# Turning the normed Q by DMA transposes instead of TensorE transposes

## The edit

The normed tile is split into a high and a low float16 half where it stands, in row layout (`q_hl`): ScalarE writes the high half, VectorE the low one. Each half is then turned into `qt` by one DMA transpose of 128x512 float16, issued from ScalarE's queue. TensorE's transposes go, and with them their PSUM banks. In VectorE's body the low half of the tile before moves ahead of the wait for the exponential; ScalarE's body has the high half and its transpose ahead of the exponential, and the low half's transpose behind it. ScalarE waits, before it writes a buffer of `q_hl` again, for the two transposes that read it. TensorE waits, ahead of `mix`, for all transposes but those of the last row tile, and ahead of the last row tile for those. ScalarE's tile loop of the stage is fully unrolled. Lines that only allocate buffers and semaphores are left out here.

```diff
@@ -786,10 +787,23 @@
             for u in range(2):
                 act.wait_ge(x1_st[u], 16 * NT // 2)
-            def q_turn(qh, t, u):
-                act.wait_ge(q_mm, NT * qh + t + 1)
-                act.activation(qt[0][:, 4 * qh:4 * qh + 4, ds(t * P, P)], ps[:, 6 + u, :].rearrange("p (k n) -> p k n", k=4),
-                               ACT.Copy, scale=Q_UP).then_inc(q_hi, 1)
+            def q_high(qh, t, u, n):
+                act.wait_ge(q_norm, NT * qh + t + 1)
+                if n is not None:
+                    act.wait_ge(qt_ld[u], 32 * n)
+                act.activation(q_hl[u][0][:, :], q_s[u][:, :], ACT.Copy, scale=Q_UP).then_inc(q_hi, 1)
+                act.wait_ge(q_hi, NT * qh + t + 1)
+                act.dma_start_transpose(qt[0][:, 4 * qh:4 * qh + 4, ds(t * P, P)], q_hl[u][0][:, :]).then_inc(qt_ld[u], 16)
+            def q_low_turn(qh, t, u):
+                act.wait_ge(q_lo, NT * qh + t + 1)
+                act.dma_start_transpose(qt[1][:, 4 * qh:4 * qh + 4, ds(t * P, P)], q_hl[u][1][:, :]).then_inc(qt_ld[u], 16)
+            def before(qh, t, i):
+                n = NT // 2 * qh + ((t - 1) // 2 if isinstance(t, int) else i)
+                return None if isinstance(n, int) and n == 0 else n
             for qh in range(2):
                 def q_body(t, u, i, s):
@@ -798,12 +812,13 @@
                     if i is not None and qh == 1:
                         for b in range(2):
                             pconv_act(act, 2 * i + s, b)
+                    done = (qh, t - 1, 1 - u) if not (isinstance(t, int) and t == 0) else (0, NT - 1, 1) if qh else None
+                    if done:
+                        q_high(*done, before(*((qh, t, i) if not (isinstance(t, int) and t == 0) else (0, NT, None))))
                     act.wait_ge(g_free, G_BASE[J_Q + qh] + t + 3)
                     act.activation(q_s[u][:, :], q_s[u][:, :], ACT.Exp, scale=1.0 / (X_UP * W_UP)).then_inc(q_exp, 1)
-                    if not (isinstance(t, int) and t == 0):
-                        q_turn(qh, t - 1, 1 - u)
-                    elif qh == 1:
-                        q_turn(0, NT - 1, 1)
+                    if done:
+                        q_low_turn(*done)
                     if i is not None and qh == 1:
                         c = 2 * i + s
                         for b in range(2):
@@ -812,7 +827,7 @@
                             act.activation(m_sb[0][:, ds(c, 1), b * HALF:(b + 1) * HALF], ps[:, b, :], ACT.Copy,
                                            scale=rks[:, ds(c, 1)]).then_inc(m_hi, 1)
-                tiles(act, q_body)
+                tiles(act, q_body, NT - 1)
             def mix_act(t, u, i, s):
                 n = turns(t, u, i, s)
@@ -835,7 +850,8 @@
                         act.wait_ge(lg_mm, t)
                     act.activation(xft[:, 4 * b:4 * b + 4, :], ps[:, 4 + b, :].rearrange("p (k n) -> p k n", k=4), ACT.Copy).then_inc(xft_ready, 1)
-            q_turn(1, NT - 1, 1)
+            q_high(1, NT - 1, 1, before(1, NT, None))
+            q_low_turn(1, NT - 1, 1)
             tiles(act, mix_act)
             act.wait_ge(wd_ready, 1)
             act.activation(wexp[:, :], wdiff[:, :], ACT.Exp).then_inc(we_ready, 1)
@@ -914,7 +930,7 @@
             pe.wait_ge(const_set, 20)
             pe.sem_inc(xt_done, 4)
             pe.sem_inc(g_free, 2)
-            for s_ in (gnn_free, x2_ready, qt_done):
+            for s_ in (gnn_free, x2_ready):
                 pe.sem_inc(s_, 2)
             def ranges_in():
@@ -1102,14 +1118,6 @@
                     split_mm(pe, [ps[:, b, :]], [ctxt[p][:, ds(c, 1), :] for p in range(2)],
                              [[w_proj[b][p][:, ds(c, 1), :] for p in range(2)]], True, True).then_inc(m_mm, 1)
-            def q_turn(g, u):
-
-                pe.wait_ge(q_norm, g + 1)
-                pe.wait_ge(qt_done, g + 1)
-                for k in range(4):
-                    mm = pe.transpose(ps[:, 6 + u, k * P:(k + 1) * P], q_s[u][:, k * P:(k + 1) * P], ident[:, :])
-                mm.then_inc(q_mm, 1)
-
             for qh in range(2):
                 pe.wait_ge(w_done, KD * (J_Q + qh + 1) + 2)
@@ -1119,16 +1127,14 @@
                     elif isinstance(t, int) and t == 1 and qh == 1:
                         pe.wait_ge(g_free, G_BASE[J_Q] + NT + 2)
                     gemm(J_Q + qh, t, u)
-                    if not (isinstance(t, int) and t == 0):
-                        q_turn(NT * qh + t - 1, 1 - u)
-                    elif qh == 1:
-                        q_turn(NT - 1, 1)
                     if i is not None and qh == 1:
                         project(2 * i + s)
                 tiles(pe, q_body)
             pe.wait_ge(m_done, 2 * KD + 2)
+            pe.wait_ge(qt_ld[0], 32 * NT)
+            pe.wait_ge(qt_ld[1], 32 * (NT - 1))
             def mix(t, u, part):
@@ -1159,10 +1165,9 @@
             def mix_body(t, u, i, s):
                 if isinstance(t, int) and t == NT - 1:
-                    pe.wait_ge(qt_done, 2 * NT + 2)
+                    pe.wait_ge(qt_ld[1], 32 * NT)
                 mix(t, u, slice(0, KD - 1))
                 if isinstance(t, int) and t == 0:
-                    q_turn(2 * NT - 1, 1)
                     pe.wait_ge(g_free, G_BASE[J_Q + 1] + NT + 2)
                 if not (isinstance(t, int) and t == 0):
                     route_turn(t - 1, 1 - u)
@@ -1543,11 +1548,9 @@
             for u in range(2):
                 dve.wait_ge(x1_st[u], 16 * NT // 2)
-            def q_turn(qh, t, u):
-                o = (slice(None), slice(4 * qh, 4 * qh + 4), ds(t * P, P))
+            def q_low(qh, t, u):
                 dve.wait_ge(q_hi, NT * qh + t + 1)
-                dve.scalar_tensor_tensor(qt[1][o], ps[:, 6 + u, :].rearrange("p (k n) -> p k n", k=4), Q_UP, qt[0][o],
-                                         ALU.mult, ALU.subtract).then_inc(qt_done, 1)
+                dve.scalar_tensor_tensor(q_hl[u][1][:, :], q_s[u][:, :], Q_UP, q_hl[u][0][:, :], ALU.mult, ALU.subtract).then_inc(q_lo, 1)
             for qh in range(2):
                 def q_body(t, u, i, s):
@@ -1564,14 +1567,14 @@
                     link(dve.tensor_reduce(qred[:, u, 0, :], q3, AX, ALU.max))
                     dve.tensor_tensor(s3, q3, qred[:, u, 0, :].to_broadcast([P, 8, 64]), ALU.subtract).then_inc(g_free, 1)
+                    if not (isinstance(t, int) and t == 0):
+                        q_low(qh, t - 1, 1 - u)
+                    elif qh == 1:
+                        q_low(0, NT - 1, 1)
                     dve.wait_ge(q_exp, NT * qh + t + 1)
                     link(dve.tensor_reduce(qred[:, u, 1, :], s3, AX, ALU.add))
                     link(dve.reciprocal(qred[:, u, 2, :], qred[:, u, 1, :]))
                     dve.tensor_tensor(s3, s3, qred[:, u, 2, :].to_broadcast([P, 8, 64]), ALU.mult).then_inc(q_norm, 1)
-                    if not (isinstance(t, int) and t == 0):
-                        q_turn(qh, t - 1, 1 - u)
-                    elif qh == 1:
-                        q_turn(0, NT - 1, 1)
                     if i is not None and qh == 1:
                         c = 2 * i + s
                         for b in range(2):
@@ -1628,7 +1631,7 @@
                 if not (isinstance(t, int) and t == 0):
                     top2(t - 1)
-            q_turn(1, NT - 1, 1)
+            q_low(1, NT - 1, 1)
             tiles(dve, mix)
             top2(NT - 1)
             dve.sem_inc(mask_ready, 1)
```

More of the change, by code:

```diff
@@ L187, in build @@
         qt = [at(f"qt{p}", 40 + 20 * p, [P, KD, NP], F16) for p in range(2)]
+        q_hl = [[at(f"q_hl{u}{p}", 180 + 2 * u + p, [P, HALF], F16) for p in range(2)] for u in range(2)]
         q_s = [at(f"q_s{u}", 168 + 2 * u, [P, HALF], F32) for u in range(2)]
@@ L243, in build @@
         ctx_mm = sem("ctx_mm"); ctx_hi = sem("ctx_hi"); ctx_done = sem("ctx_done")
-        q_exp = sem("q_exp"); q_norm = sem("q_norm"); q_mm = sem("q_mm"); q_hi = sem("q_hi"); qt_done = sem("qt_done")
+        q_exp = sem("q_exp"); q_norm = sem("q_norm"); q_hi = sem("q_hi"); q_lo = sem("q_lo"); qt_ld = [sem(f"qt_ld{u}") for u in range(2)]
         dve_q = sem("dve_q")
```

## The program it belongs to

```python
xn = layernorm(x)                                  # x: 1250 x 1024
x = x + gnn(xn) + mix(xn)                          # graph attention + linear attention
x = x + moe(layernorm(x))                          # 8 experts, top 2

# mix: 16 heads of 64
q, k, v = split(xn @ w_qkv.T)
q = softmax(q, axis=-1)                            # over the 64 columns of a head
k = softmax(k, axis=-2)                            # over the rows
context = einsum('bhnd,bhne->bhde', k, v)
attn = einsum('bhnd,bhde->bhne', q, context)
out = attn @ w_proj.T + b_proj
```

## The kernel as it stood

| What | Value |
|---|---|
| Median of the timed runs | 1286.85 us |
| Profiled execution: time, span | 1287.4 us, 1285.5 us |
| Busy share of the span: TensorE, VectorE, ScalarE, GpSimd | 93%, 62%, 30%, 14% |
| Chain that ended last: TensorE, VectorE | 81%, 11% |
| Q stage, 569 to 625 us: TensorE busy of 56.00 us | 52.79 us |
| Q stage, 625 to 689 us: TensorE, VectorE, ScalarE busy of 64.00 us | 64.00, 54.15, 27.78 us |
| Granted TensorE clock, 572 to 578, 578 to 584, 584 to 590 us | 0.91, 0.80, 1.00 |
| 256 KB weight load on SyncE's queue, issue to landing | 2.7 us median |

### Profiler output for the unedited kernel

One profiled execution on the slowest core, in us unless ns is written; L12 is line 12 of the kernel. 1 busy time (PEld: TensorE's weight loads), 2 busy tenths in 40 slices (PEclk: granted clock), 3 DMA queues, 4 the chain that ended last, 5 costly groups with the idle time before them and its releaser, 6 DMA issues.

```text
span 1285.5 us, 19896 instructions
## 1 busy us (share of the span) xinstructions
PE 1200.1 (93%) x6583; PEld 636.5 (50%) x6584; DVE 793.6 (62%) x1331; ACT 386.6 (30%) x583; POOL 177.8 (14%) x178
## 2 busy tenths in 40 slices
PE   5899999999998999999999999576999999999995
PEld 3444565566655544444544555453454454444442
DVE  5875576637753599947785555545765747647532
ACT  5432222212321123212343343315331432414210
POOL 2400000001000233300000000010221221212211
PEclk9999999989998999999999999768999999999998
DMA  6301121212120243321123454239847658565321
GB/s 232 121 25 57 47 67 55 66 33 72 48 70 29 74 143 123 111 86 41 46 69 115 164 163 147 95 112 393 299 165 273 225 156 312 189 234 163 104 79 50
DMA packets 62794, 162.45 MB, mean 126 GB/s; under 512 B 8571, under 2 KB 9387, under 8 KB 62737
## 3 DMA queue, kind: packets, MB, share of 16 engines
q1 hardware_dynamic: 48752, 113.71, 26.0%
q0 software_dynamic: 13984, 48.00, 10.7%
HBM read 129.28 MB, written 34.22 MB: 127 GB/s over the span
## 4 chain that ended last, share of the span: by engine, by line
PE 81%; DVE 11%; issue 3%; ACT 2%; DMA 2%; DVEq 1%; SPq 0%; POOL 0%; ACTq 0%; POOLq 0%
PE ps L290 24%; PE ps L291 23%; PE ps L293 23%; DVE ew L344 5%; PE ps L984 3%; PE ps L1201 1%; PE ps L1157 1%; DVE y_sb L1714 1%; PE ps L1149 1%; PE ps L1037 1%; PE ps L1110 1%; PE ps L1235 1%; PE ps L1209 1%; DVE stats L1295 1%; DVE xgt L1702 1%
## 5 line engine op out<-in xcount | busy, mean ns | idle before, releaser
L290 PE MATMUL ps<-w,xt 128*128 128x512 f16 x480 | 183.3, 382 | 0.0
L291 PE MATMUL ps<-w,xt 128*128 128x512 f16 x480 | 183.2, 382 | 0.0
L293 PE MATMUL ps<-w,xt 128*128 128x512 f16 x480 | 182.8, 381 | 0.0
L290 PE MATMUL ps<-ew,xgt 128*128 128x512 f16 x368 | 140.6, 382 | 0.0
L291 PE MATMUL ps<-ew,xgt 128*128 128x512 f16 x368 | 140.3, 381 | 0.0
L293 PE MATMUL ps<-ew,xgt 128*128 128x512 f16 x368 | 109.9, 380 | 0.0
L344 DVE SCALAR_TENSOR_TENSOR ew<-est,ew 128x1024 f16<-128x1024 f32 x88 | 102.1, 1220 | 9.3 <-ACT ew L339 9.1
L339 ACT ACTIVATE ew<-est 128x1024 f16<-128x1024 f32 x88 | 86.0, 1050 | 17.2 <-DMA est<-in_W 11.7
L1728 DVE SCALAR_TENSOR_TENSOR ga<-ps,eb 128x512 f32<-128x512 f32 x23 | 15.9, 689 | 109.6 <-PE ps L293 109.6
L868 ACT ACTIVATE ga<-ga 128x512 f32<-128x512 f32 x23 | 14.5, 630 | 214.8 <-DVE ga L1728 214.8
L293 PEld LDWEIGHTS ps<-w,xt 128*128 (+1 forms) x480 | 47.2, 98 | 57.6 <-issue 1.7
(11 more groups left out here) (271 smaller groups left out, 2243.1 us busy)
## 6 DMA issues: line engine op xcount, KB each, us to landing
est<-in_W1a SPq DMA_DIRECT2D x64, 256.0 KB, 8.0
est<-in_W1b SPq DMA_DIRECT2D x64, 256.0 KB, 8.9
est<-in_W SPq DMA_DIRECT2D x32, 512.0 KB
stage<-in_wqkv SPq DMA_DIRECT2D x48, 256.0 KB, 2.7
cnt<-cnt_scratch POOLq DMA_DIRECT2D x10, 640.0 KB, 4.8
cnt_scratch<-cnt_sb POOLq DMA_DIRECT2D x26, 240.0 KB, 2.6
x_in<-in_x SPq DMA_DIRECT2D x10, 512.0 KB, 4.1
x<-in_x SPq DMA_DIRECT2D x10, 512.0 KB, 3.2
```

The source lines that it names most:

```text
L290: pe.matmul(o, lhs[0], rhs[n][0], start=first, stop=False, skip_group_check=True)
L291: pe.matmul(o, lhs[0], rhs[n][1], start=False, stop=False, skip_group_check=True)
L293: mm = pe.matmul(o, lhs[1], rhs[n][0], start=False, stop=last, skip_group_check=True)
```

## Timing with the edit

The kernel needs nearly the same time, 0.18% more.

The changed kernel takes 1288.94 us (median of 20 runs, 1285.78 to 1291.05), the kernel before 1286.32 us (20 runs beside it, 1284.12 to 1288.96). The ratio is 1.0018, 95% interval 1.0011 to 1.0025: 2.6 us slower, where 3.3 us faster had been forecast.

The account below looks back on a forecast made before the run. TensorE was taken to bound the kernel where the change acts, busy for all of the second Q half. Sum: -8.8 - 3 + 5.5 + 1.5 + 1.5 = about -3.3 us, giving 1283.5 us, range 1277 to 1300.

Parts of the forecast that it names:

- Twenty times 0.44 us of TensorE's transposes: Q stage: the four transposes hold TensorE 0.44 us per tile; removing them for all 20 tiles saves 8.8 us.
- as full as TensorE: Second Q half: VectorE was taken to be as full as TensorE, its tile falling to about 6.2 us.
- The front: First Q tiles: TensorE's 3.21 us wait and about 1.2 us of low clock shrink; about 3 us comes back.
- ScalarE's waits: In the loops, ScalarE's waits were counted as another 1 to 2 us lost, entered as +1.5 us.
- three times 0.34: ScalarE's queue: a transposing issue was estimated at three times SyncE's plain issue of 0.34 us; ScalarE holds if near 1 us.
- wait of 0.70 us for the exponential: Second Q half: VectorE's low half fills the 0.70 us that it waited for the exponential.
- danger case: One transposing issue holds ScalarE 2 us or more: its tile exceeds 7.5 us, TensorE waits, kernel about 1300 us.
- The seam: Before the product with M, TensorE waits for both transposes of tile 8: some 5 to 6 us idle, entered as +5.5.
- The low clock behind the seam: After TensorE's idle time before the product with M: 1 to 2 us of low clock, entered as +1.5 us.

## Review

### Why the prediction was wrong

The main cause: at the seam between the Q products and the product with M, TensorE waits for the transposes of row tile 8 (of tiles 0 to 9), 10.57 us idle, and then runs 5.0 us at 1.2 GHz, which costs 2.4 us more. That eats the 9.8 us that the Q stage gained. The low transpose of tile 8 took 8.4 us to land, where the median of all is 2.8, because loads that SyncE starts at the same moment hold the DMA engines: from 679 to 683 us the loads had 99.3% of the engines' time and the transposes moved nothing.

With two plain copies in place of each transpose, the kernel stood 9.94 us at the seam and took 1290.79 us; with the wait for tile 8 moved from the start of the product with M to its row tile 2, that kernel took 1277.60 us, 0.7% under the kernel before. So with copies the wait at the seam alone decides between faster and slower. The same move in the kernel with transposes was not run; that it would gain there too is argued from the similar stand and time, not shown.

Point by point, as the prediction summed it:

- Twenty times 0.44 us of TensorE's transposes, -8.8 us. Right: the tiles were bound by TensorE, and the transposes left the chain. VectorE, which the prediction called as full as TensorE, was in fact busy 54.15 of 64.00 us in the second half before.
- The front, the first tiles of the stage, -3 us: right in kind and somewhat small. The first wait fell from 3.21 to 0.82 us, since the next product waits only for its bank, and the clock did not fall: before, eight matmuls had stood 0.43 us apart instead of 0.22, another 1.7 us.
- ScalarE's waits, +1.5 us: about 2.0 measured. A transposing issue takes 1.21 us, near the "three times 0.34" of the prediction. But it is ScalarE's hold ahead of the high half of M that reaches TensorE. VectorE lost its wait of 0.70 us for the exponential, as forecast, and got one of 0.47 us for that high half; seven of eight projections started about 0.26 us late, the other 0.13, and a tile of the second half took about 6.75 us, where the prediction had 6.5. With four plain copies in place of each transpose, which hold ScalarE 2.5 us, the kernel took 1313.04 us; the prediction's danger case, 2 us of issue and about 1300 us, was real, but the hold stayed below it.
- From the start of the first subtraction (572.58 us before, 569.81 after) to the end of the last Q product (689.12 and 676.53) the stage is 9.8 us shorter. Up to here the sum held: -8.8 - 3 + 1.5 = -10.3 (the last two of the 20 turns had stood behind this stretch).
- The seam, +5.5 us idle: this is the step that failed, with 10.57 measured. The place and the transpose waited for were named rightly (the low one of tile 8, issued behind tile 9's exponential), and so was its issue, 2.1 us behind the last Q product. Its landing was priced at 2.7 us, that of a weight load alone. It took 8.4 us: SyncE starts x1m, the norm's weights and the first expert weights, 2.0 MB, as soon as that same Q product ends. These loads kept the transposes' queue still until 683 us, and then three transposes shared the engines with the rest of the loads until 687. At the median landing of 2.8 us the stand would have been about 678.62 + 2.8 - 676.53 = 4.9 us, an estimate that meets the forecast. Holding the loads back, in the kernel with four copies per transpose, took 3.6 us off the stand (10.01 to 6.41); how much that would give with transposes was not run.
- The low clock behind the seam, +1.5 us: 2.4 measured. The matmuls stayed at 1.2 GHz until 692.1, 5.0 us after TensorE had started again.

With the sizes as measured: -8.8 - 4.1 + 2.0 + 10.6 + 2.4 = +2.1 us, and the medians differ by 2.6 us. Between the first subtraction and the end of the product with M, the two profiled executions differ by 2.5 us. In front of it the one after is 2.8 us ahead, and in the experts it falls 2.7 us behind, where the change alters nothing; single executions of one kernel spread by almost 5 us, so these parts are not read as effects.

The Trainium skill, "DMA: Bandwidth & Descriptors", section "Issuing engines are not separate DMA queues", states that DMAs started by different engines run on the same 16 DMA engines and interleave. The trace agrees: a transpose on ScalarE's queue landed 8.4 us after issue while SyncE's loads filled the engines; for the first part of that time they did not interleave but waited, and from 683 to 684 us packets of both queues moved. The same page, "Rules for kernel authors", advises to issue a DMA early and to wait on its semaphore late; with two plain copies per transpose the kernel with the later wait took 13.2 us less than the one without, which agrees.

### What to carry to other kernels

When work moves from an engine to a DMA, price its landing by what else starts at that moment, not by a quiet load: the end of a stage is where other queues release their loads too. Put the consumer's wait close to the tile that first reads the data; one wait for the whole stage turns the last tile's latency into idle time, and a low clock behind it. And count each issue as time of the engine that issues it: find what stands behind it in that engine's program.

### What the runs showed of the hardware

- A DMA transpose of 128x512 float16 holds ScalarE's queue 1.21 us; a plain copy from the same queue 0.62 us, whether of 128x128 or of 128x256; SyncE's 256 KB loads of expert weights 0.33 to 0.38 us in the median.
- A DMA transpose landed 2.8 us after its issue in the median. With two plain copies of the same bytes each landed 2.0 us after its own issue, the second issued 0.6 us behind the first, so both were there after about 2.6 us, an estimate from these medians. At the seam the kernels stood 10.57 and 9.94 us. So turning in flight cost little over moving.
- While 2.0 MB of loads from SyncE's queue held the DMA engines, transposes from ScalarE's queue moved no packet for 4 us, and the slowest landed 8.4 us after its issue.
